# A gated block-sparse linear with LoRA: the third row pair by seven products in place of eight, with idle transposes and new instruction orders

**Trace summary.** How to read it: one execution, slowest core, us unless ns; L and a number is a source line. 1 busy time by engine, 2 the same in 40 slices (tenths; PEclk the granted TensorE clock), 3 DMA queues, 4 the chain that set the end, 5 groups by cost and what they waited for, 6 DMA issues and landing times.

```text
span 423.6 us, 6111 instructions
## 1 busy us (share of the span) xinstructions
PE 413.8 (98%) x1857; PEld 336.3 (79%) x1857; DVE 379.4 (90%) x580; ACT 239.9 (57%) x427; POOL 74.3 (18%) x73
## 2 busy tenths in 40 slices
...
GB/s 288 424 416 161 63 356 264 296 221 290 220 279 198 275 333 366 335 310 295 351 219 224 200 131 268 226 304 351 334 295 360 342 132 140 173 205 129 240 227 195
DMA packets 45280, 110.51 MB, mean 261 GB/s; under 512 B 4928, under 2 KB 6208, under 8 KB 44480
## 3 DMA queue, kind: packets, MB, share of 16 engines
...
...
## 4 chain that ended last, share of the span: by engine, by line
PE 92%; DVE 3%; DMA 1%; issue 1%; ACT 0%; DVEq 0%
PE psA L1015 29%; PE psA L1017 28%; PE psA L1016 28%; PE psA L1114 4%; DMA a_raw<-in_up_dram 1%; PE psM L1052 1%; PE psM L1061 1%; PE psM L1068 0%; DVE cst L1519 0%; DVE cst L1513 0%; DVE temp L1418 0%; DVE cnt L1344 0%; PE psA L1052 0%; DVE cst L1499 0%; ACT a_raw L1246 0%
## 5 line engine op out<-in xcount | busy, mean ns | idle before, releaser
L1015 PE MATMUL psA<-b_hi,a_hi 128*128 128x512 f32 (+1 forms) x444 | 173.1, 390 | 0.1
L1017 PE MATMUL psA<-b_hi,a_lo 128*128 128x512 f32 (+1 forms) x444 | 172.1, 388 | 0.0
L1016 PE MATMUL psA<-b_lo,a_hi 128*128 128x512 f32 (+1 forms) x444 | 172.0, 387 | 0.0
L1015 PEld LDWEIGHTS psA<-b_hi,a_hi 128*128 128x128 f32 x444 | 83.4, 188 | 17.6 <-issue 0.8
L1017 PEld LDWEIGHTS psA<-b_hi,a_lo 128*128 128x128 f32 x444 | 83.4, 188 | 17.3
L1016 PEld LDWEIGHTS psA<-b_lo,a_hi 128*128 128x128 f32 x444 | 83.4, 188 | 16.5
L1398 DVE TENSOR_TENSOR b_lo<-b_raw,b_hi 128x512 fp32r<-128x512 f32 (+2 forms) x78 | 58.7, 783 | 1.3 <-ACT b_hi L1239 1.1
L1239 ACT ACTIVATE b_hi<-b_raw 128x512 fp32r<-128x512 f32 (+2 forms) x66 | 44.8, 716 | 22.8 <-DVE b_raw L1408 6.7
L1283 ACT ACTIVATE snaps<-psA 128x512 f32<-128x512 f32 x39 | 22.9, 591 | 43.8 <-PE psA L1017 43.8
L1225 ACT ACTIVATE a_hi<-s_raw 128x512 fp32r<-128x512 f32 x52 | 31.1, 623 | 21.2 <-DVE s_raw L1389 21.1
L1398 DVE TENSOR_TENSOR a_lo<-s_raw,a_hi 128x512 fp32r<-128x512 f32 x52 | 36.9, 722 | 0.6 <-ACT a_hi L1225 0.4
...
## 6 DMA issues: line engine op xcount, KB each, us to landing
...
```

The source lines that it names most:

```text
L1015: nc.tensor.matmul(ps, l_hi, r_hi, start=first, stop=False, skip_group_check=True)
L1016: nc.tensor.matmul(ps, l_hi, r_lo, start=False, stop=False, skip_group_check=True)
L1017: return nc.tensor.matmul(ps, l_lo, r_hi, start=False, stop=over, skip_group_check=True)
```

**Timings so far.**

| | before |
|---|---|
| median of 3 runs | 425.62 us (424.98 to 426.81) |
| the profiled execution: its own time | 425.27 us |
| its span in the trace | 423.6 us |
| TensorE matmuls (PE) | 413.8 us busy, 98%, 1857 instructions |
| VectorE (DVE) | 379.4 us busy, 90%, 580 instructions |
| ScalarE (ACT) | 239.9 us busy, 57%, 427 instructions |
| GpSimd (POOL) | 74.3 us busy, 18%, 73 instructions |
| chain that ended last | PE 92%, DVE 3%, DMA 1%, issue 1% |

**Reference program.**

```python
xn = _layernorm(x, axis=-1)
w  = weight * block_mask            # 1024 x 1024, zero in 32 x 32 blocks that are off
s  = einsum('bsk,nk->bsn', xn, w) + bias
# per batch: coeffs = softmax over 8 experts, from the mean of xn
base  = einsum('bsi,oi->bso', xn, W_org)
h     = einsum('bsi,eir->bser', xn, lora_down)
delta = einsum('be,bser,ero->bso', coeffs, h, lora_up)
out = x + s * silu(base + delta)
```

**Modification.** Group 2 goes over to the seven products of the Strassen scheme, so that there are 114 products of this kind in place of 115; its two row tiles are still loaded in natural layout and transposed on TensorE. Its products take B11, B21, T2, T1, T3, then T4 and B22, as numbers 16 to 20, 22 and 23 of the new list. Seven entries Z of four transposes of the identity each, whose results nobody reads, are put into TensorE's list ahead of the first product. All five lists, and the list of DMA issues, are written anew; ScalarE copies the transposes of group 2 straight from PSUM. Of the lists only the parts around the start are shown.

```diff
 GROUPS = 16
 PAIRS = 8
-WFIRST = 3
+WFIRST = 2
+NATURAL = 3
...
+IDLE = 4
...
-    for pairs in ((0, 1), range(2, WFIRST)):
+    for pairs in ((0, 1),):
...
-    TX0.0 CP0 TX0.1 P0 TX1.0 TX1.1 TX2.0 CP1 P1 TX2.1 P2 P3 CP2 TX3.0 P4 TX3.1 P5 P6 K CP3 P7 TX4.0 TX4.1 P8 P9
-    P10 P11 TX5.0 TX5.1 P12 P13 P14 P15 P16 BP6 BP7 P17 P18 P19 P20 BP8 P21 P22 BP9 P23 P24 BP10 BP11 P25 P26
...
+    Z0 Z1 Z2 TX0.0 CP0 Z3 TX0.1 Z4 Z5 Z6 P0 TX1.0 TX1.1 CP1 TX2.0 TX2.1 P1 P2 TX3.0 TX3.1 P3 CP2 P4 CP3 P5 TX4.0
+    TX4.1 P6 P7 TX5.0 TX5.1 P8 P9 BP6 P10 K P11 P12 P13 BP7 P14 P15 P16 P17 BP8 P18 BP9 BP10 P19 P20 P21 P22 P23
+    P24 BP11 P25 P26 P27 BP13 BP12 P28 P29 P30 P31 P32 P33 P34 P35 BP14 P36 BP15 P37 P38 P39 P40 P41 P42 G0 P43
...
-    HB0.6.0 HB0.4.0 TC5.0 BA7 BC6 BC7 X9 BA8 X10 BA9 X11 H12 BC8 H13 H15 HB0.5.0 HB0.3.0 BA10 PB3.0 BC9 BA11 H14
-    X13 H19 H16 QS24 X12 H18 H17 PB4.0 PB4.1 H21 BC10 H20 BC11 BA13 QS26 BA12 X15 X14 H26 QS28 QS29 D0 H24 H22
...
+    H9 X7 X8 HB0.4.0 BC6 H14 BA7 H10 HB0.6.0 H15 H11 BC7 X9 PB2.0 BA8 X10 QS16 HB0.3.0 H12 BA9 BC8 PB2.1 H13
+    BA10 BC9 PB3.0 H18 QS18 X11 QS20 BC10 H20 H16 X12 QS21 H19 H22 H17 BA11 H21 H23 X13 QO22 H25 PB4.0 BA12 BC11
...
-    SN0 SN2 CA0.1 CB0 CM0 W0.0 W0.1 W0.2 SN1 LN1.0 CB1 CM1 V0 SN3 W1.1 VB0.0.1 V2 VB0.0.3 R1 VB0.1.0 VB0.0.0 CB2
-    VB0.0.2 VB0.1.1 QC2 CM2 V1 CA3.1 SN4 CB3 V3 V6 R0 V4 VB0.7.0 V5 KD CM3 W3.0 SN5 VB0.2.0 V8 T0.0.3 QC3 QC7
-    LN5.0 V10 R4 V7 R3 R2 QC6 V11 T0.0.4 QC12 QC13 V9 VB0.6.0 VB0.4.0 N7 N6 QC15 QC18 R6 S3.2 QC14 R5 N8 QC19
-    V12 S3.4 V15 V13 N9 VB0.3.0 V14 S4.1 QC22 QC23 BD V16 PB3.1 R8 V17 DT0.1 VB0.5.0 DT0.2 V19 DT0.3 V20 S4.4
...
+    SN0 LN0.0 CA0.1 CB0 LN0.1 CM0 W0.2 W0.3 W0.1 VB0.0.2 W0.0 VB0.0.1 SN1 SN2 VB0.0.3 LN1.0 VB0.0.0 LN2.0 CB1
+    LN2.1 CM1 SN4 R0 SN3 V4 V2 V0 LN3.1 SN5 VB0.1.1 V3 V1 CA3.1 CB2 V5 V6 CM2 CB3 VB0.1.0 R1 QC2 CM3 QC3 R3 W3.0
+    VB0.7.0 VB0.2.0 V7 T0.0.3 S2.3 T0.0.1 S2.1 R5 R2 R4 V8 T0.0.4 QC7 S2.2 QC6 VB0.4.0 S2.4 V14 V9 V10 N6 V11
+    VB0.6.0 N7 QC12 QC14 QC13 QC15 KD BD VB0.3.0 VB0.5.0 V12 V13 S3.2 N8 V15 R6 QC20 PB3.1 V18 V16 V20 N9 V17
...
-            if t // 2 < WFIRST:
+            if t // 2 < NATURAL:
...
         def xq_count(u):
-            return len([p for p in range(u % 2, u + 1, 2) if p >= WFIRST])
+            return len([p for p in range(u % 2, u + 1, 2) if p >= NATURAL])
...
-                    elif 6 <= t < 2 * WFIRST + 2:
+                    elif 6 <= t < 2 * NATURAL + 2:
...
+                elif kind == "Z":
+                    for _ in range(IDLE):
+                        nc.tensor.matmul(psA[:, ACC - 1, 0:P], ident[:, :], ident[:, :], start=True, stop=True,
+                                         is_transpose=True)
...
                 elif kind == "TC":
                     _, t, kh = st
                     if t < 2:
+                        act.wait_ge(pe_TX, tx_num[(t, kh)] + 1)
+                    elif t // 2 >= WFIRST:
                         act.wait_ge(pe_TX, tx_num[(t, kh)] + 1)
                     else:
```

More of the change, by code:

```diff
@@ L109 @@
     """
[L110 to L124, removed]
@@ L125 @@
-    LB25 LB27 LR26 LR29 LB31 ST105 LB29 LR28 LR31 ST107 LR30 ST108 ST111 ST112 ST113 TS0 TS1
-    """,
-    """
-    TX0.0 CP0 TX0.1 P0 TX1.0 TX1.1 TX2.0 CP1 P1 TX2.1 P2 P3 CP2 TX3.0 P4 TX3.1 P5 P6 K CP3 P7 TX4.0 TX4.1 P8 P9
-    P10 P11 TX5.0 TX5.1 P12 P13 P14 P15 P16 BP6 BP7 P17 P18 P19 P20 BP8 P21 P22 BP9 P23 P24 BP10 BP11 P25 P26
-    P27 BP12 BP13 P28 P29 P30 P31 P32 P33 P34 BP14 P35 P36 P37 P38 BP15 G0 P39 P40 P41 P42 P43 P44 P45 P46 P47
-    P48 P49 P50 P51 P52 P53 P54 P55 P56 P57 P58 E0.0.1 G1 E0.1.1 E0.0.2 E0.1.2 E0.0.6 E0.1.6 E0.0.5 E0.1.5
@@ L132 @@
[L132 to L136, removed]
@@ L137 @@
-    P105 P106 P107 P108 P109 P110 P111 P112 P113 P114
-    """,
-    """
-    CA0.0 TC0.0 TC0.1 CA1.0 CA1.1 TC1.0 H0 TC2.0 HB0.0.3 H6 HB0.0.1 TC1.1 H2 HB0.1.0 CA2.1 HB0.0.0 CA2.0 HB0.0.2
-    TC2.1 HB0.1.1 H4 H1 H5 CA3.0 H7 TC3.0 H3 HB0.7.0 TC3.1 HB0.2.0 H8 X6 TC4.0 H10 TC4.1 BA6 X8 H11 TC5.1 X7 H9
-    HB0.6.0 HB0.4.0 TC5.0 BA7 BC6 BC7 X9 BA8 X10 BA9 X11 H12 BC8 H13 H15 HB0.5.0 HB0.3.0 BA10 PB3.0 BC9 BA11 H14
-    X13 H19 H16 QS24 X12 H18 H17 PB4.0 PB4.1 H21 BC10 H20 BC11 BA13 QS26 BA12 X15 X14 H26 QS28 QS29 D0 H24 H22
@@ L144 @@
[L144 to L158, removed]
@@ L159 @@
-    QS99 H93 H97 QF98 H95 H98 QO100 QS103 H96 QF102 QF101 QS105 H99 H100 QO107 QS106 QF105 QS109 QF108 H101 H102
-    QS111 QF111 QF112 QO113 TF0 TF1
-    """,
-    """
-    SN0 SN2 CA0.1 CB0 CM0 W0.0 W0.1 W0.2 SN1 LN1.0 CB1 CM1 V0 SN3 W1.1 VB0.0.1 V2 VB0.0.3 R1 VB0.1.0 VB0.0.0 CB2
-    VB0.0.2 VB0.1.1 QC2 CM2 V1 CA3.1 SN4 CB3 V3 V6 R0 V4 VB0.7.0 V5 KD CM3 W3.0 SN5 VB0.2.0 V8 T0.0.3 QC3 QC7
-    LN5.0 V10 R4 V7 R3 R2 QC6 V11 T0.0.4 QC12 QC13 V9 VB0.6.0 VB0.4.0 N7 N6 QC15 QC18 R6 S3.2 QC14 R5 N8 QC19
@@ L171 @@
-    V47 UT0.3.0 UT0.3.1 UT0.2.1 S8.4 QC55 UT0.2.0 VU0.7.1 QC56 VU0.1.0 VU0.1.1 UT0.4.0 QC58 UT0.4.1 VU0.2.0
-    VU0.2.1 VU0.5.1 VU0.6.1 GB1 VU0.6.0 EG0.0.0 EG0.1.0 VU0.5.0 VU0.7.0 EA0.1.0 VU0.3.0 V55 VU0.3.1 V48 EG0.0.1
-    VU0.4.1 VB1.0.1 EG0.1.1 VU0.4.0 EG0.0.3 EA0.0.3 EA0.0.0 EA0.1.3 VB1.2.0 EA0.0.2 EA0.0.1 VB1.2.1 EA0.1.2
-    EA0.1.1 VB1.1.0 T1.0.3 VB1.0.0 T1.1.1 T1.1.3 EG0.2.0 T1.1.2 VB1.3.1 VB1.1.1 EG0.3.0 T1.0.2 EA0.3.0 EA0.2.0
-    T1.1.4 VB1.0.3 VB1.4.1 EG0.2.1 VB1.3.0 VB1.0.2 VB1.4.0 EG0.2.3 EG0.3.1 EA0.2.3 EA0.2.2 V50 EA0.3.3 VB1.2.2
@@ L176 @@
-    EA0.2.1 VB1.1.2 EA0.3.2 EA0.3.1 VB1.2.3 T1.3.1 T1.2.3 V49 VB1.1.3 VB1.3.2 VB1.3.3 T1.3.3 T1.2.2 T1.3.2
-    T1.2.4 T1.3.4 VB1.4.2 VB1.4.3 V51 V52 V54 VB1.5.0 VB1.5.2 VB1.5.1 VB1.5.3 S9.3 V53 VB1.6.3 VB1.6.2 VB1.6.0
-    QC60 VB1.6.1 QC64 S9.1 QC65 QM64 V59 QM60 GC1 V57 V56 V58 QR60 S9.4 S10.1 QR64 QM65 S10.3 S10.2 QR65 QM66
-    V60 QC67 V61 QM67 V63 QR66 S10.4 QC70 V62 V65 QM70 V64 QR67 S11.1 V68 V66 V67 S11.2 QC74 S11.4 QM72 QC73
-    QR72 V69 V73 QR70 V70 V74 QM74 QR74 QM73 QR73 QC77 S12.1 QM77 QR77 S12.2 QM79 S12.4 QC80 V72 QM80 QR79 V71
@@ L181 @@
-    S12.3 V76 QR80 UT1.1.1 V75 VU1.1.1 UT1.1.0 VU1.1.0 QC83 UT1.3.0 UT1.3.1 QM83 QC84 UT1.2.0 UT1.2.1 QM84 QR83
-    QR84 QM85 VU1.5.1 UT1.4.0 UT1.4.1 VU1.2.0 QR85 VU1.2.1 VU1.6.0 VU1.6.1 QC86 EG1.0.0 VU1.4.1 EA1.0.0 QM86
-    VU1.5.0 QR86 EG1.0.1 VU1.7.0 EG1.1.0 VU1.7.1 VU1.3.0 VU1.4.0 VU1.3.1 EA1.1.0 EG1.0.3 EG1.1.1 EA1.0.3 EA1.0.2
-    VB2.0.0 EA1.1.3 VB2.2.0 VB2.1.0 EA1.0.1 VB2.0.1 EA1.1.2 EA1.1.1 T2.0.3 T2.1.1 T2.0.2 VB2.2.1 T2.0.4 EG1.3.0
-    VB2.1.1 T2.1.3 EG1.2.0 EA1.3.0 EA1.2.0 VB2.3.0 VB2.3.1 T2.1.4 EG1.2.1 VB2.0.2 VB2.0.3 VB2.4.1 VB2.4.0
@@ L186 @@
-    EG1.2.3 EG1.3.1 EG1.3.3 EA1.2.3 EA1.3.3 V78 EA1.2.2 VB2.2.2 EA1.2.1 VB2.1.2 EA1.3.1 EA1.3.2 T2.2.1 T2.3.1
-    V77 VB2.2.3 VB2.1.3 T2.2.2 VB2.3.2 T2.3.3 VB2.3.3 T2.3.2 T2.2.4 T2.3.4 VB2.4.2 VB2.4.3 V79 VB2.5.2 V80
-    VB2.6.3 VB2.5.0 VB2.5.1 VB2.6.2 VB2.5.3 V81 VB2.6.0 V82 S13.1 S13.2 V87 VB2.6.1 S13.3 V83 QC92 QC88 QC93 V86
-    V84 V85 V88 QM92 S14.2 QM93 QM88 QR88 QR92 QM94 V89 V92 QR94 QC98 QR93 S14.3 QC95 S15.1 V90 V91 QM95 S15.2
-    V93 V95 V94 QR95 QM98 QC101 QM100 QR98 V97 QC102 QR100 QM101 QR101 QM102 V99 QC105 V96 V100 V98 QM107 QC108
@@ L191 @@
-    QM105 S15.4 QR105 QM108 QR107 QR108 QC111 V101 QM111 QC112 V102 QR111 QM112 QR112 QM113 TQ0 QR113 TM0 TQ1
-    TR0 TM1 TR1
-    """,
-    """
-    SR0 LN0.0 SR2 LN0.1 LN2.0 LN2.1 W0.3 SR1 LN1.1 W1.0 SR3 LN3.1 LN3.0 W2.0 SR4 LN4.0 LN4.1 SR5 XR6 LN5.1
-    T0.0.1 T0.0.2 XR7 XR8 XR9 S3.1 S3.3 XR10 XR11 S4.2 XR12 XR13 XR14 XR15 S5.4 S7.2 EG0.1.3 T1.0.1 T1.0.4
-    EG0.3.3 T1.2.1 S9.2 S11.3 EG1.1.3 T2.0.1 T2.1.2 T2.2.3 S13.4 S14.1 S14.4 S15.3 QR102
+    LX0 LM0 LW0.1 LW0.0 LX1 LX2 LM1 LX4 LW1.1 LW1.0 LX3 LX5 LM2 LM3 LW2.0 LI LW3.0 LK ST3 RS0 LX6 RS1 RS2 LX7
@@ new lines @@
+    RS4 LY LX8 LT6 ST2 RS3 RS5 LX10 LX9 LT7 ST7 ST6 LT8 LX12 ST13 LX11 RS6 ST12 LT9 ST15 LX13 DL0 ST14 RS8 LX14
+    RS7 LX15 ST17 ST22 ST20 LT11 LT10 ST24 LT12 RS9 DS0.0 DS0.1 ST23 DL1 ST27 LT13 ST29 ST30 RS10 RS12 DS1.0
+    RS11 DS1.1 ST31 DL2 LT14 ST36 ST34 LT15 ST37 DS2.0 DS2.1 ST38 DL3 ST41 RS13 LG8.1 ST43 ST44 LG8.0 ST45 DS3.0
+    LU0.1.1 LU0.1.0 DS3.1 ST48 LU0.7.0 LU0.7.1 ST51 LU0.3.0 LE0.1.0 LD0.0.0 LU0.3.1 LD0.0.3 LU0.2.0 LE0.0.0
+    LD0.0.1 ST50 LU0.2.1 LD0.1.0 LD0.1.1 ST56 LE0.0.1 LD0.0.2 LD0.1.2 LE0.1.1 LE0.0.3 LD0.3.0 LE0.1.3 LD0.1.3
@@ new lines @@
+    LE0.0.2 LD0.2.0 LD0.2.1 LE0.1.2 ST57 LE0.3.0 LE0.2.0 LD0.3.1 LD0.3.2 LE0.2.1 LD0.2.2 LE0.3.1 RS14 LE0.2.3
+    LD0.3.3 LE0.3.3 LE0.2.2 LE0.3.2 LG9.0 LD0.2.3 RS15 ST55 ST54 LB3 LB1 LR1 LB0 LR0 LG9.1 LR2 LG10.0 LG10.1 LR3
+    LR5 LG11.0 LB4 LB7 LB2 ST65 ST63 ST59 LB5 LR6 LR4 LB6 LG11.1 ST64 ST66 LR7 LB8 LR9 LR8 LG12.0 LB9 ST69
+    LG12.1 LR10 LB11 LB12 LB10 ST71 ST73 LR12 ST72 LU1.1.1 LR11 LR13 LU1.1.0 LB13 LU1.7.0 LB14 ST78 ST76 LU1.7.1
+    LD1.0.0 LU1.3.0 LU1.3.1 LD1.1.0 LB15 LU1.2.0 LD1.1.1 LU1.2.1 LR15 LD1.0.3 LR14 ST79 LD1.0.1 LE1.0.0 LD1.0.2
@@ new lines @@
+    LE1.1.0 LD1.1.2 LE1.0.1 LD1.3.0 LD1.2.0 LE1.0.3 LE1.1.1 LE1.1.3 LD1.1.3 LD1.3.1 LE1.0.2 LE1.1.2 LD1.2.1
```

(50 more changed lines are left out.)

24 lines of the change are left out of this document (added).

**After the run.** Slower: a run takes 0.55% more time than it did.

| | before | changed |
|---|---|---|
| median | 425.98 us (424.02 to 426.81, 8 runs) | 427.88 us (426.82 to 429.37, 8 runs) |
| ratio, 95% interval | | 1.0055 (1.0036 to 1.0074) |
| profiled execution: own time, span | 425.27, 423.6 us | 427.78, 425.7 us |

What follows compares the result with a forecast made beforehand. The prediction took TensorE, busy for 98% of the span, as the bound: -2.75 us for one product less and +1.7 us for the wait for T1 made about -1 us, so 424.5 us, between 420.3 and 429.

Steps and rivals of the forecast that it cites:

- a product less: TensorE's path: a product of twelve matmuls, 0.23 us apart, is removed; claimed -2.75 us.
- a wait of TensorE for the weight sum T1: At product 19, third pair: VectorE delivers T1 late, so the product starts 1 to 5 us later, likeliest +1.7.
- a clock gain of 2.5 us at the start: First unsplit product: idle transposes hold the clock and could bring back 2.5 us; VectorE was expected to take it away.
- ScalarE's three more halves and snapshots and the tail stay off the path: ScalarE's added work and the kernel's end: claimed not to lengthen the path, with no term in the sum.
- The reckoning: At product 19: due at 77 us, or 74.5 with the clock held; T1 expected at 78 to 82 us.
- The durations taken from VectorE's rows: VectorE's work ahead of and including T1's low half: about 12 us, by rows of 2.28 and 0.68.
- The way to a slower kernel that the prediction named: TensorE waits 5 us or more for T1, its clock halves, costing 2.5 us again: about 430 us; slower had 0.25.

**Why the prediction was wrong.**

The prediction summed -2.75 us for a product less and +1.7 us for a wait of TensorE for the weight sum T1, and let a clock gain of 2.5 us at the start be eaten by VectorE: about -1 us, 424.5. Measured were 427.88 us against 425.98, slower by 0.36 to 0.74%, inside the range of 420.3 to 429 but on the other side.

**The step that failed is what was left out of the sum: the rest of the kernel.** The prediction followed the change to product 19, the first that reads T1, and put everything behind it at nothing ("ScalarE's three more halves and snapshots and the tail stay off the path"). But all lists are new to the end. This is the main cause of the measured outcome: from the first weight-building product (about 187 us) to TensorE's last matmul the same TensorE work takes 234.48 us, where it took 231.38. These +3.1 us turn a lead of 0.96 us into an arrear of 2.14. TensorE's waits in that stretch are 3.6 us in place of 1.0, and three are new: 1.4 us for a snapshot that stands in ScalarE's list behind a scaling that waits for its DMA, 0.8 us for a low half of a weight, and 1.0 us for an eviction by ScalarE, which itself waited 1.9 us for VectorE. With the old start and only the orders behind it new, the same three waits were there, and the stretch took 233.51 us: 2.1 of the 3.1 us come with the new orders alone, by one trace. With a product's worth of matmuls more ahead of them the three waits came as well, 2.9 us in sum: they move with TensorE and take up none of a delay.

**Up to the first weight-building product the sum came out, by other terms and so by luck.** In the traces the changed kernel starts that product at 186.64 us, the kernel before at 187.60: -0.96 us.

- The clock gain of 2.5 us was rightly not counted in full. The idle transposes keep the granted clock at 1.00 from 10 to 20 us (0.66 before), and the first unsplit product takes 3.70 us, where it took 6.04. TensorE then waits 1.68 us ahead of that product for a copy by ScalarE and 0.87 us behind it for a normalised tile from VectorE. Without the idle transposes (and with the old orders behind the start) the first weight-building product came 1.2 us later. That is what they are worth there, where the sum had nothing; at the end nothing of it could be measured (427.43 us without them, 428.37 with them).
- The wait for T1 did not come. The reckoning had T1's low half at 78 to 82 us and product 19 due at 77. VectorE finished the low half at 77.80 us, as early as its list allowed (9.8 to 10 us busy in every ten from 10 to 90 us), and product 19 started at 78.94 without waiting. The durations taken from VectorE's rows held: the instructions of 2048 elements took 2.28 or 2.29 us and those of 512 elements 0.68 or 0.69. The Trainium skill states, on "VectorE: DVE Perf Modes" in the section on the TRN2 errata, (N+151)/0.96 ns for a float32 addition of two tensors, which is 691 and 2291 ns; the trace agrees, for subtractions.
- Product 19 was 2 us later than the 77 us of the reckoning all the same, and 1.3 us of that have a reason that was not in the sum: one small transpose, put ahead of product 10, waits 1.30 us at 51.43 us for ScalarE. With it behind product 10, on two kernels with this start, the first weight-building product came 1.8 and 0.9 us earlier and the time fell by 1.0 and 1.9 us, each a difference of two ratios whose intervals overlap.
- The terms that have a number (2.7 us for twelve matmuls less, 1.2 us for the idle transposes, 1.3 us of wait) make -2.6 us. Some 1.6 us of delay up to that point have no measured term of their own; the first unsplit product starts 0.87 us later than before.
- The way to a slower kernel that the prediction named, 5 us or more of waiting for T1 and a clock that then falls, did not happen: there was no wait for T1, and the granted clock is 1.00 over the whole trace.

**A product less was worth its 2.75 us in the changed kernel, but not for the reason given.** The price was taken from TensorE being busy for 98% of the kernel before. There a product is worth nothing: with eleven of the twelve matmuls of one product of group 2 left out and nothing else changed, that kernel took 425.53 us, ratio 0.9996 (0.9977 to 1.0015). TensorE, 1.7 us earlier behind that product, waited at 98 and 102 us for VectorE, whose timeline had moved by 0.6 us at most. That TensorE shows no idle time there means only that the two arrive together: before, the low half of T3 ends at 102.25 us and the product that reads it starts at 102.40. In the changed kernel the price holds: with twelve matmuls put back it took 431.17 us, where it had taken 427.88. What stands between the two in the traces is the new order of VectorE's list, which fills 10 to 20 us (9.86 us busy, 5.18 before) and brings the low halves of T1 and T3 from 93 and 102 us to 78 and 80. That this is what made the product worth its time is read from the waits; no run changed VectorE's list alone.

**The waits behind are not separate errors that could be mended one by one.** With the snapshot moved up by one entry its wait was gone, but TensorE waited 1.8 us in all for two low halves at 305 and 307 us and 2.1 us, in place of 1.0, for the eviction; the kernel took 429.95 us, 2 us more than without the move. With the old orders put back behind the new start the three waits were gone too, 3.6 us of others stood in their place, and the kernel took 428.37 us, ratio 1.0071 (1.0044 to 1.0097). The stretch is 231.4 and 231.6 us in the two traces of kernels that have the old orders from end to end (before, and with one product less), and 232.6 to 236.4 us in the eight with a new start, a new rest or both.

**What stays open.** Why the old orders are slower behind the new start is not settled, so it is not shown that the new orders of the rest are worse than any others would be behind this start. Three kernels had the new start and the old rest (as it was; without the idle transposes; with the small transpose later). They reach the first weight-building product at 187.11, 188.28 and 185.35 us and take 428.37, 427.43 and 427.36 us: what the start gains or loses does not show at the end. In their traces the late waits of VectorE are for loads and stores (up to 2.9 us), and they differ from one of the three to the next. The executions of the first of them spread over 4.2 us, so one trace of each does not tell a cause from chance. All five lists were exchanged together, so no run tells which list carries the loss. That the old lists fit the arrival times of the old start is an explanation that was only argued.
